# Attention plus Mamba block on one core: the same calls in another order in four engine queues

### What does this kernel compute?

```python
xn = group_norm(x, gamma, beta)                       # 8 groups
q, k, v = split(einsum('oc,bcn->bon', w_qkv, xn))
attn = softmax(einsum('bcn,bcm->bnm', q, k) * C ** (-0.5))
x = x + einsum('oc,bcn->bon', w_proj, einsum('bcm,bnm->bcn', v, attn)) + b_proj
...
u = layernorm(x over channels) * norm_g + norm_b
zxbcdt = einsum('bld,ed->ble', u, in_w)               # z, xBC, dt
dt = softplus(dt + dt_bias)
xs, Bm, Cm = split(silu(causal_conv4(xBC) + conv_b))
state = state * exp(dt_t * A) + (dt_t * x_t) B_t      # scan over 256 tokens
y = einsum(state, C_t) + Dp * xs
y = y * silu(z); y = y * rsqrt(mean(y * y) + EPS) * rms_w
out = einsum('bld,ed->ble', y, out_w)
attn = sigmoid(relu(mean(out) @ se1_w.T + se1_b) @ se2_w.T + se2_b)
return x + out * attn
```

### Which lines change?

Calls are moved within the queues of GpSimd, ScalarE, VectorE and TensorE. No operation and no wait within a call is changed, and the set of calls in each queue is the same.

```diff
--- before.py
+++ after.py
@@ -299,19 +299,19 @@
 
             layer_rstd(0, 0)
             layer_rstd(0, 1)
+            masked_decay(0, 0)
             layer_rstd(1, 0)
+            masked_decay(0, 1)
             layer_rstd(1, 1)
-            masked_decay(0, 0)
-            masked_decay(0, 1)
             masked_decay(0, 2)
+            wide_decay(0)
             masked_decay(0, 3)
-            wide_decay(0)
+            rms_rstd(0, 0)
             masked_decay(1, 0)
             masked_decay(1, 1)
+            wide_decay(1)
             masked_decay(1, 2)
             masked_decay(1, 3)
-            rms_rstd(0, 0)
-            wide_decay(1)
             rms_rstd(0, 1)
             rms_rstd(1, 0)
             rms_rstd(1, 1)
@@ -460,17 +460,17 @@
             group_norm(1)
             mix_values()
             keys_copy(0)
+            late_constants()
+            values_copy(0)
+            values_copy(1)
             softmax(0, 0)
-            values_copy(0)
             softmax(0, 1)
-            values_copy(1)
-            late_constants()
             probT_copy(0, 0)
             probT_copy(0, 1)
             softmax(1, 0)
             softmax(1, 1)
+            probT_copy(1, 0)
             h_copy(0)
-            probT_copy(1, 0)
             probT_copy(1, 1)
             layer_affine(0)
             layer_affine_delayed(0)
@@ -478,28 +478,28 @@
             conv_silu(0)
             c_copy(0)
             gate_tanh(0)
+            decays(0, 0)
+            layer_affine(1)
             h_copy(1)
-            layer_affine(1)
-            decays(0, 0)
             decays(0, 1)
             dt_exp(1)
             decays(0, 2)
-            decays(0, 3)
+            conv_silu(1)
             chunk_state(0)
             square(0, 0)
-            conv_silu(1)
+            decays(0, 3)
+            c_copy(1)
             square(0, 1)
+            gate_tanh(1)
             decays(1, 0)
-            c_copy(1)
-            gate_tanh(1)
             decays(1, 1)
             decays(1, 2)
-            decays(1, 3)
             chunk_state(1)
             square(1, 0)
+            decays(1, 3)
             squeeze(0)
+            square(1, 1)
             excite(0)
-            square(1, 1)
             squeeze(1)
             excite(1)
 
@@ -759,25 +759,24 @@
                 nc.vector.scalar_tensor_tensor(res[:, p, :], ps_out[:, 0:N], gate_t[:, p:p + 1], base[:, p, :],
                                                ALU.mult, ALU.add).then_inc(s_res, 1)
 
-            keys_copy(1)
+            tokens(0)
+            tokens(1)
             taps()
             row_max(0, 0)
             row_max(0, 1)
-            tokens(0)
-            tokens(1)
+            keys_copy(1)
+            weights()
             row_max(1, 0)
-            weights()
             row_max(1, 1)
             residual(0, 0)
+            residual(0, 1)
             layer_stats(0, 0)
-            residual(0, 1)
             layer_stats(0, 1)
             layer_scale(0, 0)
             layer_scale(0, 1)
             residual(1, 0)
             layer_stats(1, 0)
             residual(1, 1)
-            layer_stats(1, 1)
             dt_argument(0)
             dt_magnitude(0)
             softplus(0, 0)
@@ -791,54 +790,55 @@
             softplus(0, 8)
             softplus(0, 9)
             softplus(0, 10)
+            conv_silu(0)
+            layer_stats(1, 1)
+            token_inputs(0)
             layer_scale(1, 0)
-            conv_silu(0)
             layer_scale(1, 1)
-            token_inputs(0)
+            mask_products(0)
             gate_silu(0)
+            weigh(0, 0)
             layer_affine(1)
-            mask_products(0)
+            state_inputs(0)
             dt_argument(1)
             dt_magnitude(1)
-            state_inputs(0)
-            weigh(0, 0)
             weigh(0, 1)
-            weigh(0, 2)
             softplus(1, 0)
             softplus(1, 1)
             softplus(1, 2)
+            gated(0, 0)
             softplus(1, 3)
             softplus(1, 4)
-            weigh(0, 3)
             softplus(1, 5)
             softplus(1, 6)
+            conv_silu(1)
+            weigh(0, 2)
             softplus(1, 7)
-            gated(0, 0)
+            sum_of_squares(0, 0)
             softplus(1, 8)
             softplus(1, 9)
             softplus(1, 10)
+            weigh(0, 3)
             carried(0)
             gated(0, 1)
-            sum_of_squares(0, 0)
-            conv_silu(1)
+            mask_products(1)
+            token_inputs(1)
+            rms_scale(0, 0)
+            weigh(1, 0)
             gate_silu(1)
-            rms_scale(0, 0)
+            state_inputs(1)
+            weigh(1, 1)
             sum_of_squares(0, 1)
-            token_inputs(1)
-            mask_products(1)
+            gated(1, 0)
             rms_scale(0, 1)
-            state_inputs(1)
-            weigh(1, 0)
-            weigh(1, 1)
             weigh(1, 2)
+            carried(1)
             weigh(1, 3)
-            gated(1, 0)
-            carried(1)
             sum_of_squares(1, 0)
+            gated(1, 1)
             rms_scale(1, 0)
+            sum_of_squares(1, 1)
             finish(0)
-            gated(1, 1)
-            sum_of_squares(1, 1)
             rms_scale(1, 1)
             finish(1)
 
@@ -1127,15 +1127,15 @@
                 mm(ps_se[:, 1:2], pl[0:BP * HID, L_SE2T:L_SE2T + 128], hidden[:, p:p + 1],
                    start=True, stop=True).then_inc(s_gatep, 1)
 
+            transpose_x()
             project_keys(0)
+            project_values(0)
+            scores(0)
+            project_values(1)
             project_keys(1)
-            scores(0)
-            scores(1)
-            transpose_x()
-            project_values(0)
-            project_values(1)
             weights()
             transpose_prob(0, 0)
+            scores(1)
             transpose_prob(0, 1)
             attend(0, 0)
             attend(0, 1)
@@ -1147,46 +1147,46 @@
             transpose_u(0)
             project_dt(0)
             convolve(0)
+            transpose_h(1)
             project_z(0)
-            transpose_h(1)
             transpose_s(0)
             segment_sums(0, 0)
+            products(0)
             transpose_u(1)
-            products(0)
             segment_sums(0, 1)
+            segment_sums(0, 2)
             project_dt(1)
-            segment_sums(0, 2)
             convolve(1)
-            segment_sums(0, 3)
-            project_z(1)
-            chunk_state(0)
             chunk_output(0, 0)
             chunk_output(0, 1)
+            chunk_state(0)
+            project_z(1)
+            segment_sums(0, 3)
+            out_project(0, 0)
+            chunk_output(0, 2)
             carried(0)
-            chunk_output(0, 2)
-            out_project(0, 0)
+            products(1)
             chunk_output(0, 3)
+            transpose_s(1)
             segment_sums(1, 0)
             segment_sums(1, 1)
-            transpose_s(1)
-            products(1)
+            segment_sums(1, 2)
             out_project(0, 1)
-            segment_sums(1, 2)
+            chunk_output(1, 0)
+            chunk_state(1)
+            chunk_output(1, 1)
             segment_sums(1, 3)
+            carried(1)
+            chunk_output(1, 2)
+            out_project(1, 0)
+            chunk_output(1, 3)
+            squeeze(0)
             transpose_out(0, 0)
-            chunk_state(1)
-            chunk_output(1, 0)
-            chunk_output(1, 1)
-            carried(1)
+            out_project(1, 1)
             transpose_out(0, 1)
-            out_project(1, 0)
-            squeeze(0)
-            chunk_output(1, 2)
             excite(0)
-            chunk_output(1, 3)
+            squeeze(1)
             transpose_out(1, 0)
-            out_project(1, 1)
-            squeeze(1)
             transpose_out(1, 1)
             excite(1)
 
```

### What did one profiled run look like?

The page is one execution under the profiler, slowest core; times in us unless marked ns, Lnnn a source line. Parts: engine busy times, 40 slices in busy tenths (PEclk is TensorE's granted clock), DMA queues, the critical chain, the costliest instruction groups (busy, mean ns, idle before and its releaser), DMA issues.

```text
span 61.3 us, 1011 instructions
## 1 busy us (share of the span) xinstructions
PE 49.6 (81%) x328; PEld 33.3 (54%) x330; DVE 37.6 (61%) x141; ACT 25.3 (41%) x62; POOL 19.5 (32%) x42
## 2 busy tenths in 40 slices
PE   0999599967956969945899999999999999981600
PEld 0225267866927845614458446776585479751400
DVE  0076459867895875899791995453447995443320
ACT  0712532789526091434383503381770642220300
POOL 6901699700053062079200000059904000304000
PEclk9999999999999999999999999999999999996555
DMA  0780000000000000000000000000000000001011
GB/s 0 190 296 0 0 0 0 0 0 0 0 0 0 16 0 0 0 0 0 0 0 0 0 0 0 0 16 0 0 0 0 0 0 0 0 29 57 0 59 37
DMA packets 869, 1.07 MB, mean 17 GB/s; under 512 B 96, under 2 KB 736, under 8 KB 864
## 3 DMA queue, kind: packets, MB, share of 16 engines
q1 hardware_dynamic: 576, 0.53, 3.1%
q10 hardware_dynamic: 288, 0.48, 2.1%
HBM read 0.74 MB, written 0.26 MB: 16 GB/s over the span
## 4 chain that ended last, share of the span: by engine, by line
PE 60%; DVE 15%; issue 8%; ACT 7%; POOL 3%; POOLq 1%; DVEq 0%; ACTq 0%
PE bank L1041 11%; PE bank L854 6%; PE bank L938 5%; PE bank L1026 3%; PE bank L985 3%; PE bank L904 3%; PE bank L1090 3%; PE bank L1006 3%; DVE u L591 2%; PE bank L1083 2%; PE bank L1065 2%; DVE s L680 2%; PE bank L970 2%; ACT probT L379 2%; PE bank L886 2%
## 5 line engine op out<-in xcount | busy, mean ns | idle before, releaser
L282 POOL TENSOR_SCALAR_AFFINE_SELECT am<-a 128x512 f32<-128x512 f32 x8 | 5.3, 698 | 14.0 <-DVE a L672 14.0
L1041 PE MATMUL bank<-am,after 128*128 128x512 f32 x16 | 8.2, 605 | 0.1
L854 PE MATMUL bank<-busy 128*128 128x512 bf16 x18 | 6.4, 481 | 1.4 <-POOL busy L238 1.4
L430 ACT ACTIVATE decay<-bank 128x512 f32<-128x512 f32 x8 | 4.8, 594 | 5.5 <-PE bank L1041 5.5
L297 POOL TENSOR_TENSOR yrs<-yve,minus_half 128x2 f32<-128x2 f32 x4 | 3.2, 802 | 9.7 <-DVE yve L741 9.7
L277 POOL TENSOR_TENSOR lrs<-lve,minus_half 128x2 f32<-128x2 f32 x4 | 2.8, 700 | 8.7 <-DVE lve L583 8.7
L713 DVE TENSOR_TENSOR att<-decay,gm 128x512 f32<-128x512 f32 x8 | 5.1, 683 | 0.7 <-ACT decay L430 0.7
L938 PE MATMUL bank<-vals,probT 128*128 128x65 f32 x32 | 4.0, 277 | 1.3 <-ACT probT L379 1.3
L854 PEld LDWEIGHTS bank<-busy 128*128 128x128 bf16 x20 | 2.2, 119 | 4.7 <-issue 3.0
L938 PEld LDWEIGHTS bank<-vals,probT 128*128 128x128 f32 x32 | 3.7, 191 | 0.9 <-issue 0.5
L374 ACT ACTIVATE prob<-bank,neg_max 128x256 f32<-128x256 f32 x8 | 3.2, 482 | 1.9 <-DVE neg_max L560 1.9
(11 more groups left out here) (143 smaller groups left out, 107.3 us busy)
## 6 DMA issues: line engine op xcount, KB each, us to landing
params_late<-in_late ACTq DMA_DIRECT2D x1, 341.0 KB, 3.7
out<-res SPq DMA_DIRECT2D x2, 128.0 KB, 2.0
params_early<-in_early SPq DMA_DIRECT2D x1, 129.0 KB, 3.2
xc<-in_x ACTq DMA_DIRECT2D x1, 128.0 KB, 2.8
xc<-in_x SPq DMA_DIRECT2D x1, 128.0 KB, 2.6
```

Source lines behind the costliest of these rows:

```text
L282: nc.gpsimd.affine_select(out=am[:, p, k, :, :], in_=a[:, p, k, :].unsqueeze(2).to_broadcast([128, NH, T]), compare_op=ALU.is_ge, fill=0.0 ...
L430: nc.scalar.activation(decay[:, p, k, :, :].rearrange("p h t -> p (h t)"), ps_S[(K * p + k) % len(ps_S)][:, :], ACT.Exp).then_inc(s_decay, 1)
L854: mm(where[:, 0:min(columns, 512)], busy[:, 0:128], busy[:, 0:min(columns, 512)], start=True, stop=True)
L1041: mm(ps_S[(K * p + k) % len(ps_S)][:, :], after[:, :], am[:, p, k, :, :].rearrange("p h t -> p (h t)"), start=True, stop=True).then_inc(s_ ...
```

### What were the times without the change?

| what | value |
|---|---|
| time, median of 2 runs | 63.39 us (62.35 to 64.43) |
| the profiled execution: its time, its span | 63.02 us, 61.3 us |
| granted TensorE clock, mean | 0.954 |
| busy: PE, PEld, DVE, ACT, POOL | 49.6, 33.3, 37.6, 25.3, 19.5 us |
| chain that ended last, shares | PE 60%, DVE 15%, issue 8%, ACT 7%, POOL 3% |

### What was predicted before the run?

TensorE bounds the kernel, its queue nearly gapless from 28.3 to about 54 us. Attention 1.8 us and earlier s about 0.5 us, with the end's cost and return cancelling, give 63.4 - 2.3 = 61.1 us, range 59.6 to 62.8.

### Faster or slower?

The new kernel took 61.25 us (median of 11 runs, 59.76 to 62.26), the kernel before 64.02 us (median of 10 runs, 62.35 to 64.78, the two of the table above among them). The profiled execution took 60.47 us with a span of 58.8 us, beside 63.02 and 61.3 us.

A forecast was written before the change was run, and what follows sets the result against it.

The forecast's parts named there:

- TensorE's full stretch from 28.3 us on passes an earlier start to the end: TensorE, transposes of the convolution output to about 54 us: hardly a gap, so time won ahead should pass to the end.
- The attention part brings 1.8 us: Attention on ScalarE and TensorE: reordered calls remove waits of 0.49, 0.34 and most of 0.96 us, 1.8 us in all.
- The waits of 0.49 and 0.34 us: TensorE, attention: transposes waiting 0.49 us for a value copy, first attention products 0.34 us for a copied transpose; both vanish.
- the third wait: TensorE before the products at 18.89 us: copying second pair's first transposed probabilities ahead of h removes most of 0.96 us.
- Making s of the first pair ahead of the second pair's scalings brings 0.5 us: VectorE: two scalings (0.91 us) and last layer statistics move behind s, for which TensorE waited 1.56 us; gains about 0.5 us.
- Moves inside the full stretch bring little by themselves: TensorE, 28.3 to about 54 us: what is moved inside the full stretch should bring little by itself.
- The first pair's finish ahead of the last scaling costs 0.4 us, and two small TensorE calls give it back: VectorE, end: finish delays last scaling some 0.4 us; two TensorE calls moved behind the last projection return about as much.
- The strongest way to a slower kernel: TensorE waits 3 to 4 us at second pair's products if second s comes no earlier; about 65 us, slower 0.10.

### Why the kernel is faster, and where the prediction was right and wrong

The main cause, shown by the runs: TensorE's queue reaches the last output projection 2.93 us earlier, counted from the group norm scaling (44.77 us, not 47.70). Over half of that is waits of TensorE taken away in the attention part, which the full queue behind passes on; most of the rest is won inside the full queue itself. The calls up to the second pair's attention in the new order alone give 1.55 us, the calls behind the second pair's convolution (the late part) alone 1.26 us, and adding the calls between the two (the middle) to the attention part 0.11 us; the three make 2.92 us. Behind the projection the sum does not change (4.22 and 4.21 us to the end of the last VectorE operation). In the profiled executions the span fell by 2.5 us, as the scaling itself came 0.14 us later and the last store took 0.30 us longer. The median time fell from 64.02 to 61.25 us, ratio 0.963 (0.954 to 0.972).

The prediction said 61.1 us from 63.4 us, a fall of 2.3 us, in five steps.

- *TensorE's full stretch from 28.3 us on passes an earlier start to the end.* Right. With only the attention part in the new order the stretch started 1.56 us and ended 1.55 us earlier, and with the copy of h put back ahead of the copy of the probabilities TensorE was 0.29 us later at the start and 0.30 us at the end. The Trainium skill, in PSUM — Partial Sum Buffer, section Engine vs sequencer instructions, says that the queues of VectorE, ScalarE and GpSimd are strictly first in, first out, and that matmuls keep program order. The traces agree: the scalings of the second pair's u, at 26.28 us ahead of s (27.11 us) in the kernel before, stand at 27.79 us behind s (25.27 us) in the new one.
- *The attention part brings 1.8 us.* Right in size for the most part (1.57 us at the transposes of u), and wrong in one of its terms. The waits of 0.49 and 0.34 us did vanish, and attend(0, 0) came 0.95 us earlier; what gave the 0.12 us above their sum was not isolated. The term that was too large is the third wait: most of 0.96 us was to go by copying the probabilities ahead of h. But the products wait for both copies, and TensorE's idle time shown there is still 0.78 us, part of which is a zero matmul without a record. With the two copies put back in the old order TensorE was 0.3 us later, so that is what the swap is worth. Another 0.32 us, which the prediction did not have, stand in the traces ahead of both copies: VectorE makes the second image's part of h ahead of the first layer statistics, and TensorE's transposes of h no longer wait 0.27 us for it. No run changes this by itself.
- *Making s of the first pair ahead of the second pair's scalings brings 0.5 us.* The start was right: adding the middle, which holds this move, to the new attention part moved the transposes of s 0.63 us forward. The gain was wrong: 0.11 us reached the last output projection. The scalings came later, and TensorE took 1.36 us instead of 0.49 us over the four transposes of the second pair's u, waiting for them (0.42 us of the lead was gone by the second convolution, as other gaps closed). The forecast had seen that these calls move behind s, and had not asked who would wait for them.
- *Moves inside the full stretch bring little by themselves.* This is the largest step that failed. With only the late part in the new order they brought 1.26 us. With only the end in the new order 0.60 us of it was there: two transposes, the squeeze and the excite matmuls of the first pair no longer stand ahead of the second pair's last chunk outputs, where they held TensorE for 0.74 us, and two of them now run between the last chunk output and the projection, where TensorE waits for VectorE anyway (0.84 us with them, 0.83 us before). A full queue can be shortened on the way to its last critical call without one matmul less. The other 0.66 us was not isolated. In the kernel before, the second pair's products started at 44.76 us, just behind the end of the copy of C at 44.72 us, with a wait of up to 0.15 us; with the late part alone in the new order they follow without one, as the second s starts at 38.28 us and not at 42.71 us. Summed by source line from one matmul's start to the next, no line differs by more than 0.2 us between the trace with the end alone and that with the whole late part new, so the rest is many small pieces and not one wait.
- *The first pair's finish ahead of the last scaling costs 0.4 us, and two small TensorE calls give it back.* The cost was near 0.4 us: the factor was ready at 53.33 us and the scaling started at 53.65 us, and from the last output projection to this scaling it takes 2.01 us, not 1.73, 0.28 us more. What gives back was larger: with the end alone changed, 0.60 us were won ahead of the projection and 0.31 us lost behind it. In the whole new kernel even this loss is not seen, since from the scaling to the end of the last VectorE operation it took 2.20 us, and 2.49 us in the kernel before and 2.52 us with the end alone. The clock fits this: from the last output projection on the granted clock was 0.99 in the new kernel, 0.65 in the kernel before and 0.79 with the end alone.

That the total came out near was thus partly luck: 0.2 and 0.4 us too much for attention and middle stood against 1.26 us that were not counted. The start was off too: 63.4 us was the median of two executions, the median of ten is 64.02 us, so the medians fell by 2.8 us and not by 2.3 us. The strongest way to a slower kernel, TensorE standing still ahead of the second pair's products, did not come about, as VectorE began the second s at 36.63 us in the new kernel, and the products at 39.78 us found it and its copy (ended at 39.29 us) ready.

One comparison stays open. With the attention part alone put back, the traces give 1.38 us from attend(0, 0) on, but the measured ratio was 0.994 (0.984 to 1.005), which allows 1.0 us at most.

### What carries over to other kernels?

In an in-order queue that is full, ask of every call between here and the last critical call whether the end needs it by then; those that do not (the first half's output work here) go behind it, into the wait that the last call has anyway. A call moved back to let another pass must be followed to its own reader: here, of 0.63 us won at s, 0.52 us was lost again behind it. And measure such parts between two instructions of one trace: the executions of one kernel here differ by 2.4 us, while the stretch from the transposes of s to the last output projection took 25.39, 25.40 and 25.39 us in three kernels that have it in the same order.

### What did the hardware show that was not expected?

TensorE starts some executions slower than others. The zero matmuls behind the group norm's sums, 512 columns in bf16 and four in a row, took 1.04 us in five of the eight profiled executions, among them the kernel before and the new one, and 1.89 us in three. TensorE's timeline of the new kernel, and of the one with the copy of h first, which has the same calls up to here:

```profile
5.72 1.04 PE L854 MATMUL bank<-busy 128*128 128x512 bf16 x4
6.60 0.60 PE L878 MATMUL bank<-ident,xc 128*128 128x128 f32 x4
...
9.72 0.71 PE L894 MATMUL bank<-mix,xn 128*128 128x128 f32 x4
```

```profile
5.98 1.89 PE L854 MATMUL bank<-busy 128*128 128x512 bf16 x4
7.67 1.06 PE L878 MATMUL bank<-ident,xc 128*128 128x128 f32 x4
...
9.37 1.06 PE L894 MATMUL bank<-mix,xn 128*128 128x128 f32 x4
...
11.43 0.71 PE L894 MATMUL bank<-mix,xn 128*128 128x128 f32 x4
```

The four take 0.22 us each (5.72 to 6.60 us) and 0.42 us each (5.98 to 7.67 us), the two levels of 2.4 and 1.2 GHz, and four matmuls of L894 take 1.06 us at 9.37 us and 0.71 us at 11.43 us in the second kernel. Yet the granted clock reads 1.00 for both in these stretches. Up to attend(0, 0) this cost 1.71 us (15.27 and 13.56 us), and 1.25 us between two kernels with the old attention part (15.62 and 14.37 us). What TensorE had been given before was alike: eight zero matmuls, which took 3.48 us in the one and 3.60 us in the other, then the small matmuls of the sums. That this is what spreads the times of one kernel (62.35 to 64.78 us) is likely from its size, but was not tested. The Trainium skill, in TensorE: Matmul & The Clock Gate, section What's actually happening, says that how many matmuls run slow at the start varies from run to run of the same kernel. The two traces above, of kernels that are the same up to there, differ in this way.

At the end the clock differs between executions too, and no run shows what decides it. In the kernel before, TensorE stood 1.34 us before the last squeeze, and the one transpose and the excite matmuls behind it took 0.48 and 0.58 us; in the new kernel it stood 1.14 us, and two transposes and the excite took 0.44 and 0.38 us. The granted clocks from the last output projection on were 0.65 and 0.99. With only the end in the new order TensorE also stood 1.14 us, and yet the two transposes and the excite took 0.60 and 0.58 us, at 0.79; so the shorter standing alone does not keep the clock up.

From the end of VectorE's last operation to the end of the span, where the last store runs, it took 2.65 us in the kernel before, 2.95 us in the new one, and 2.08 to 2.14 us in all six experiments. The spans alone therefore understate the gain of this change against theirs; what makes the difference was not tested.
